# Four graph layers: inputs laid out by the host, one statistics instruction for two blocks, and a subtraction moved to GpSimd

## The diff under test

The host also passes x transposed, `adj` transposed, W0 transposed and the small vectors as columns, and x and the output block by block, so that each partition's part lies together. Layer 0 projects straight from the loaded `xT_in`; ScalarE makes `maskT` from the loaded `adj_in`, and the transposes of x for layer 0 and of the mask go, with the ScalarE copy of the former. The mask product in the scores is one of 256 columns in the place of two of 128. One `bn_stats` reads two blocks element by element in turns, so that its two running statistics are those of the blocks; `bn_aggr` goes, and factors for the variances are folded into later steps. `seen` is kept for two graphs at a time. The subtraction that makes `low` goes from VectorE to GpSimd; the factor UP is now in the normalization of layer 2. `ORDER` and `BANKS` are new, as are the depths of some rings (`xT_in` 3, `fxT` 9 to 7).

```diff
-                    sp.dma_start(adj_in(u)[:, :, :], adj_blocks[u]).then_inc(fast_adj_in[u % (ADJ * H)], 16)
+                        sp.wait_ge(fast_act[(n - ADJ) % K], at("act", "mask", u - ADJ * H))
+                    sp.dma_start(adj_in(u)[:, :, :], adj_turned[u]).then_inc(fast_adj_in[u % (ADJ * H)], 16)
...
+            def load_xT(l, n, k):
+                for u in graphs(n):
+                    if n >= XT_IN:
+                        sp.wait_ge(fast_pe[(n - XT_IN) % K], at("pe", "h0", u - XT_IN * H))
+                    sp.dma_start(xT_in(u)[:, :], x_turned[u]).then_inc(fast_xT_in[u % (XT_IN * H)], 16)
...
+            def low_part(l, n, k):      # GpSimd
+                for u in graphs(n):
+                    pool.wait_ge(fast_act[k], at("act", "high", u))
+                    nc.gpsimd.tensor_tensor(lo(u)[:, :, :], xs(u)[:, :, :], hi(u)[:, :, :], ALU.subtract).then_inc(fast_pool[k], 1)
...
-                    nc.scalar.activation(maskT(u)[:, :, :], place("maskT", u).bitcast(BF16).rearrange("p (b n) -> p b n", b=NB), ACT.Identity,
-                                         bias=1.0, scale=-1.0).then_inc(fast_act[k], 1)
+                    act.wait_ge(fast_adj_in[u % (ADJ * H)], loaded(u, ADJ))
+                    nc.scalar.copy(maskT(u)[:, :, :], adj_in(u)[:, :, :]).then_inc(fast_act[k], 1)
...
-            def low_part(l, n, k):      # VectorE
-                for u in graphs(n):
-                    dve.wait_ge(fast_act[k], at("act", "high", u))
-                    nc.vector.scalar_tensor_tensor(out=lo(u)[:, :, :], in0=xs(u)[:, :, :], scalar=UP, in1=hi(u)[:, :, :],
-                                                   op0=ALU.mult, op1=ALU.subtract).then_inc(fast_dve[k], 1)
...
+                nc.vector.tensor_tensor(seen[:, :, :, :], seen[:, :, :, :], raw_pair(n).bitcast(I32), ALU.bitwise_or).then_inc(seen_step, 1)
...
-                    for b in range(NB):
-                        last = nc.vector.bn_stats(fstats[:, u, b, :], fres(u)[:, b, :])
-                    last.then_inc(fast_dve[k], 1)
-
-            def moments(l, n, k):
+                    nc.vector.bn_stats(fstats[:, u, :, :].rearrange("p b k -> p (b k)"), fres(u)[:, :, :].rearrange("p b d -> p d b")).then_inc(fast_dve[k], 1)
...
-                nc.vector.memset(wait_carrier[:, k:k + 1], 0.0)
-                for u in graphs(n):
-                    for b in range(NB):
-                        last = nc.vector.bn_aggr(fmv[:, u, b, :], fstats[:, u, b, :])
-                    last.then_inc(fast_dve[k], 1)
...
-            def transposed_mask(l, n, k):      # TensorE
...
-                            last = nc.tensor.transpose(view[:, c, b * P:(b + 1) * P], raw(u)[:, b, c * P:(c + 1) * P], ident_bf[:, :])
...
                     for b in range(NB):
-                        last = nc.tensor.matmul(place(f"h{l}", u)[:, b * HC:(b + 1) * HC], fxT(u)[:, b * P:(b + 1) * P], w_fast[:, int(l), :],
+                        last = nc.tensor.matmul(place(f"h{l}", u)[:, b * HC:(b + 1) * HC], (xT_in if l == "0" else fxT)(u)[:, b * P:(b + 1) * P], w_fast[:, int(l), :],
...
-                        for b in range(NB):
-                            last = nc.tensor.matmul(place("score", u)[:, c * N + b * P:c * N + (b + 1) * P], raw(u)[:, b, c * P:(c + 1) * P], minus_big[:, :],
-                                                    start=False, stop=b == NB - 1)
+                        last = nc.tensor.matmul(place("score", u)[:, c * N:(c + 1) * N], minus_big[:, :], raw(u)[:, c, :], start=False, stop=True)
```

More of the change, by code:

```diff
@@ L1 @@
+import math
 from contextlib import ExitStack
@@ L168 @@
 BANKS = {
[14 rows of a table removed]
-}
-WHOLE = tuple(n + l for n in ("dT", "top", "gains", "logits", "peak", "dmax", "shift", "rsum", "rinv", "var", "center", "pow") for l in "0123") + ("fscale",)
-PHASES = {"maskT": 1, "xT0": 1, "h0": H, "rows0": 1, "out0": H, "xT1": 1, "h1": H, "rows1": 1, "out1": H,
[12 rows of a table added]
+}
+WHOLE = tuple(n + l for n in ("dT", "top", "gains", "logits", "peak", "dmax", "shift", "rsum", "rinv", "var", "center", "pow") for l in "0123") + ("fscale", "seen")
+PHASES = {"h0": H, "rows0": 1, "out0": H, "xT1": 1, "h1": H, "rows1": 1, "out1": H,
           "xT2": 1, "score": H, "out2": 1, "agg": 1, "out3": 1}
@@ L221, in counts @@
     return found, value
+UP_SQUARE = UP * UP
 COUNTS = {"pe": counts("pe"), "act": counts("act"), "dve": counts("dve", apart=("seen",)), "pool": counts("pool")}
@@ L255, with res_gnn_kernel @@
 HELD_BEFORE = holders()
-def res_gnn_kernel(nc, x, adj, W0, a_src0, a_dst0, W1, a1, a2_0, a2_1, a2_2, a2_3, bias2, adj3, W3, bias3, out):
+def res_gnn_kernel(nc, x, adj, W0, a_src0, a_dst0, W1, a1, a2_0, a2_1, a2_2, a2_3, bias2, adj3, W3, bias3, x_laid, x_turned, adj_turned, W0_turned, vector_columns, out):
     B, N, D = x.shape
@@ L284, in res_gnn_kernel @@
         w_nat = sb("w_nat", [P, 2, D])
-        a_row = sb("a_row", [4, P])
-        a_col = sb("a_col", [P, 2, 2])
+        columns = sb("columns", [P, 8])
         a_rep = sb("a_rep", [P, 2, P])
@@ L294, in res_gnn_kernel @@
         wd_rep = sb("wd_rep", [P, 2, P])
-        a2 = sb("a2", [P, 4])
+        a_col = columns[:, 0:4].rearrange("p (l k) -> p l k", l=2)
+        a2 = columns[:, 4:8]
         w3 = sb("w3", [P, R, D])
         bias = sb("bias", [P, 2, NB, D])
+        bias_up = sb("bias_up", [P, NB, D])
         banks = bank("banks", [P, 8, 512])
@@ L312, in res_gnn_kernel @@
         ps_xw = banks[:, 6:8, :]
-        ps_w = [banks[:, 6, 0:HC], banks[:, 7, 0:HC]]
+        ps_w = banks[:, 7, 0:HC]
+        ps_c = banks[:, 6, 0:2]
         def ring(name, depth, shape, dt=F32):
@@ L323, in res_gnn_kernel @@
         adj_in = ring("adj_in", ADJ, [P, NB, N], I32)
-        raw = ring("raw", RAW, [P, NB, N], BF16)
+        xT_in = ring("xT_in", XT_IN, [P, N])
+        raw_all = sb("raw_all", [P, RAW * H, NB, N], BF16)
         maskT = ring("maskT", MASK, [P, NB, N], BF16)
@@ L342, in res_gnn_kernel @@
         fscale = sb("fscale", [P, B, NB])
-        fstats = sb("fstats", [P, B, NB, 6])
-        fmv = sb("fmv", [P, B, NB, 2])
+        fstats = sb("fstats", [P, B, NB, 3])
         fcenter = sb("fcenter", [P, B, NB])
@@ L347, in res_gnn_kernel, with raw, raw_pair @@
         frstd = sb("frstd", [P, 4, B, NB])
+        def raw(u):
+            return raw_all[:, u % (RAW * H), :, :]
+        def raw_pair(n):
+            return raw_all[:, n % RAW * H:n % RAW * H + H, :, :]
         def vals(u):
@@ L386, in res_gnn_kernel @@
         rstd = sb("rstd", [P, NB])
-        seen = sb("seen", [P, NB, N // 2], I32)
-        seen_off = sb("seen_off", [P, NB, N // 2], I32)
-        seen_bad = sb("seen_bad", [P, NB, N // 2])
+        seen = sb("seen", [P, H, NB, N // 2], I32)
+        seen_off = sb("seen_off", [P, H, NB, N // 2], I32)
+        seen_bad = sb("seen_bad", [P, H, NB, N // 2])
         bad = sb("bad", [P, 9])
@@ L398, in res_gnn_kernel @@
         w1_in = sem("w1_in")
-        vectors_in = sem("vectors_in")
-        a_col_made = sem("a_col_made")
-        a_col_set = sem("a_col_set")
+        columns_in = sem("columns_in")
+        w0_turned_in = sem("w0_turned_in")
         weights_in = sem("weights_in")
         fast_adj_in = [sem(f"fast_adj_in_{u}") for u in range(ADJ * H)]
+        fast_xT_in = [sem(f"fast_xT_in_{u}") for u in range(XT_IN * H)]
         fast_x_in = [sem(f"fast_x_in_{u}") for u in range(X_IN * H)]
@@ L422, in res_gnn_kernel @@
         bias_cen_set = sem("bias_cen_set")
+        bias_up_set = sem("bias_up_set")
         a_rep_set = sem("a_rep_set")
@@ L438, in res_gnn_kernel @@
             loads.append((bias[:, k, :, :], bb.rearrange("(a c d) -> a c d", a=1, c=1).to_broadcast([P, NB, D])))
-        VECTORS = 16 * 3
         WEIGHTS = 16 * len(loads)
         assert TEAMS * H == B
+        LOADS_AFTER = 9
         def slot(n):
@@ L462, in load_x @@
                         sp.wait_ge(fast_dve[(n - X_IN) % K], at("dve", "res0", u - X_IN * H))
[L463 removed]
+                    sp.dma_start(x_in(u)[:, :, :], x_laid[u]).then_inc(fast_x_in[u % (X_IN * H)], 16)
+            def load_xT(l, n, k):
[3 more added lines that the diff above has]
+                    sp.dma_start(xT_in(u)[:, :], x_turned[u]).then_inc(fast_xT_in[u % (XT_IN * H)], 16)
             def store(l, n, k):
@@ L467, in store @@
                     sp.wait_ge(fast_act[k], at("act", "norm3", u))
-                    sp.dma_start(out_blocks[u], xs(u)[:, :, :]).then_inc(fast_stored[n % XS], 16)
-            steps = {"adj": load_adj, "x": load_x, "store": store}
+                    sp.dma_start(out[u], xs(u)[:, :, :]).then_inc(fast_stored[n % XS], 16)
+            steps = {"adj": load_adj, "x": load_x, "xT": load_xT, "store": store}
             for place_in_order, (step, l, n) in enumerate(order("sp")):
-                if place_in_order == 4:
+                if place_in_order == LOADS_AFTER:
                     for dst, src in loads:
@@ L481, in load @@
                 def load(g):
```

(184 more changed lines are left out.)

11 lines of the change are left out of this document (1 added, 10 removed), and 208 rows, old and new, of tables (BANKS, ORDER).

## The program it belongs to

```python
x = LN(x + softmax(mask(leaky(s_src + s_dst), adj)) @ h)      # layer 0, h = x @ W0.T
x = LN(x + softmax(mask(leaky(f_i + f_j), adj)) @ Wh)         # layer 1, Wh = x @ W1.T
x = LN(x + sigmoid(where(adj == 1, leaky((x * a0) @ x.T), -max)) @ x + bias)   # layer 2
x = LN(x + (adj == 1) @ x @ weight[0] + bias)                 # layer 3 (relations 2 to 4 do not occur)
```

## The kernel as it stood

| | before |
|---|---|
| profiled execution | 306.1 us |
| its span in the trace | 304.3 us |
| TensorE (PE) busy | 260.4 us (86%), 2089 instructions |
| VectorE (DVE) busy | 273.3 us (90%), 1412 instructions |
| ScalarE (ACT) busy | 238.0 us (78%), 692 instructions |
| GpSimd (POOL) busy | 120.9 us (40%), 135 instructions |
| DMA, mean over the span | 59 GB/s, 17.92 MB |

### Its profile

How to read it: one execution, slowest core, us unless ns; L and a number is a source line. 1 busy time by engine, 2 the same in 40 slices (tenths; PEclk the granted TensorE clock), 3 DMA queues, 4 the chain that set the end, 5 groups by cost and what they waited for, 6 DMA issues and landing times.

```text
span 304.3 us, 7127 instructions
## 1 busy us (share of the span) xinstructions
PE 260.4 (86%) x2089; PEld 232.9 (77%) x2089; DVE 273.3 (90%) x1412; ACT 238.0 (78%) x692; POOL 120.9 (40%) x135
## 2 busy tenths in 40 slices
PE   1889979899998999889978979999899878888750
PEld 1778868799888899689878878799798767776640
DVE  2459999999999999999989989999999999997980
ACT  1245734988989759998978996795899987999871
POOL 0001102504355123454554633423354575296850
PEclk9999999999999999979999979999999999999995
DMA  7797512113012230041321010111001000201122
GB/s 212 72 251 208 175 44 69 30 34 107 0 38 70 71 103 3 1 140 37 107 69 38 0 34 4 34 37 38 0 2 37 0 3 0 54 17 37 37 78 64
DMA packets 28096, 17.92 MB, mean 59 GB/s; under 512 B 2196, under 2 KB 28056, under 8 KB 28056
## 3 DMA queue, kind: packets, MB, share of 16 engines
q1 hardware_dynamic: 27760, 17.31, 20.6%
q10 hardware_dynamic: 296, 0.13, 0.2%
HBM read 13.24 MB, written 4.19 MB: 57 GB/s over the span
## 4 chain that ended last, share of the span: by engine, by line
DVE 46%; PE 20%; ACT 16%; issue 6%; DMA 4%; POOL 3%; SPq 2%; DVEq 0%; ACTq 0%
DVE fstats L799 8%; PE banks L1082 8%; DVE wgt_all L748 8%; DVE fres L791 7%; DMA adj_in<-in_adj 4%; DVE fres L785 4%; ACT xs L612 4%; DVE fmv L807 3%; DVE wgt_all L755 2%; POOL frstd L517 2%; PE banks L1039 2%; DVE seen L707 2%; PE banks L1047 2%; ACT xs L609 2%; DVE fxTa L760 2%
## 5 line engine op out<-in xcount | busy, mean ns | idle before, releaser
L517 POOL TENSOR_TENSOR frstd<-fvar,minus_half 128x4 f32<-128x4 f32 x64 | 71.1, 1117 | 134.8 <-DVE fvar L816 108.9
L513 POOL TENSOR_TENSOR xb<-xs,bias 128x256 f32<-128x256 f32 x64 | 49.6, 789 | 40.9 <-ACT xs L609 27.7
L1082 PE MATMUL banks<-vals_all,wgt_all 128*128 128x129 f32 x512 | 62.4, 276 | 0.3 <-DVE wgt_all L748 0.3
L1082 PEld LDWEIGHTS banks<-vals_all,wgt_all 128*128 128x128 f32 x512 | 59.3, 191 | 0.9 <-issue 0.8
L748 DVE SCALAR_TENSOR_TENSOR wgt_all<-banks,gain,maskT 128x256 f32<-128x256 f32 x128 | 52.6, 474 | 2.9 <-PE banks L1039 2.7
L799 DVE BATCH_NORM_STATS2 fstats<-fres 128x6 f32<-128x128 f32 x256 | 54.7, 277 | 0.0
L612 ACT ACTIVATE xs<-fres,frstd 128x128 f32<-128x128 f32 x128 | 41.0, 405 | 10.8 <-POOL frstd L517 10.4
L551 ACT COPY fxT<-banks 128x256 f32<-128x256 f32 x96 | 31.3, 398 | 11.4 <-PE banks L1011 11.3
L1047 PE MATMUL banks<-fxT,fxTa 128*128 128x256 f32 x128 | 38.6, 402 | 1.9 <-ACT fxTa L578 1.9
L1021 PE MATMUL banks<-w_fast,fxT 128*128 128x130 f32 x256 | 36.1, 286 | 1.8 <-ACT fxT L551 0.7
L1021 PEld LDWEIGHTS banks<-w_fast,fxT 128*128 128x128 f32 x256 | 32.4, 198 | 3.0 <-issue 1.2
(11 more groups left out here) (93 smaller groups left out, 476.5 us busy)
## 6 DMA issues: line engine op xcount, KB each, us to landing
adj_in<-in_adj SPq DMA_DIRECT2D x32, 256.0 KB, 3.5
x_in<-in_x SPq DMA_DIRECT2D x32, 128.0 KB, 2.3
out<-xs SPq DMA_DIRECT2D x32, 128.0 KB, 1.9
w<-in_L_gnn_weight SPq DMA_DIRECT2D x1, 256.0 KB, 3.6
bias<-in_L_gnn_bias SPq DMA_DIRECT2D x2, 128.0 KB, 9.9
w_nat<-in_L_gnn_W ACTq DMA_DIRECT2D x2, 64.0 KB, 3.2
a<-in_L_gnn_a SPq DMA_DIRECT2D x4, 0.5 KB, 3.6
a_row<-in_L_gnn_a_src ACTq DMA_DIRECT2D x1, 0.5 KB
```

Source lines behind the costliest of these rows:

```text
L513: nc.gpsimd.tensor_tensor(xb(u)[:, :, :], xs(u)[:, :, :], bias[:, int(l) - 2, :, :], ALU.add).then_inc(fast_pool[k], 1)
L517: nc.gpsimd.tensor_tensor(frstd[:, int(l), slot(n), :], fvar[:, int(l), slot(n), :], minus_half[:, :, :], ALU.pow).then_inc(fast_pool[k], 1)
L1082: last = nc.tensor.matmul(place(f"out{l}", u)[:, b * width:(b + 1) * width], wgt(u)[:, c, b * P:(b + 1) * P], (vals if l in "01" else xs)( ...
```

## Expected

The prediction took VectorE to set the old pace and TensorE, with ScalarE close behind, to limit the changed kernel: TensorE's 235 us plus 33 us of fill, drain and waits gave 268 us, 8 times in 10 between 257 and 281.

## On the chip

Faster: a run takes 11.4% less time than it did.

The changed kernel takes 271.07 us (median of 4 runs, 270.01 to 273.21) against 306.08 us; the ratio is 0.886, 95% interval 0.879 to 0.893. That is 35 us faster, and 3 us above the forecast of 268.

The account below looks back on a forecast made before the run.

Parts of the forecast that it names:

- VectorE set the pace before: Mid-run in the old kernel: VectorE busy 49.09 of 50 us, TensorE 46.92, ScalarE 45.18, so work taken from VectorE counts.
- What leaves VectorE: VectorE's work: about 55 us leave its 273.3, ending near 218 us.
- The gain of the statistics: VectorE: 256 statistics at about 214 ns (54.7 us) become 128 at 330 to 350 ns, some 43 us; 12 go.
- The aggregation's 23.6 us: VectorE: the aggregation goes entirely, taking 23.6 us of work with it.
- the low part's 13.8: VectorE: the low part's subtraction goes to GpSimd, taking 13.8 us off VectorE.
- The small memsets: VectorE: with the halved count of "seen" instructions, they bring the total leaving VectorE to about 55 us.
- TensorE is then the limit: After the change: TensorE at about 235 us bounds the kernel, ScalarE close behind near 227, VectorE at 218.
- The sums for TensorE and ScalarE: TensorE 260.4 to about 235 (transposes 11.1 and 10.8, mask products perhaps 3); ScalarE loses 10.4, ending near 227 us.
- The idle time beside the busiest engine: Span over the busiest engine's work (fill, drain, waits): 31 us before, 33 us kept for the changed kernel.
- The fill: Start of the run: input that needs no transposing shortens it by perhaps 3 us.
- The rival, that the new lists would fit badly: New order, late GpSimd: TensorE and ScalarE stall at every hop, about 312 us; slower by over 1% given 0.03.
- The move to GpSimd: Low part: 13.8 us leave VectorE; GpSimd gets 32 subtractions, roughly 146 us, one more hop before each gather.

## Looking back

### Why the time came out near the forecast, and which steps of it were wrong

**The main cause.** The kernel is 35 us faster because VectorE, which sets the pace, has 33.0 us less work (273.3 to 240.3 us), and because the step lists were rebuilt so that it stays as busy as before (90%; idle 31.0 us before, 28.0 after). Both were needed, and each brought a like part. With the two-block statistics undone alone the changed kernel took 292.18 us: 26.3 us more work on VectorE, 21 us more time. With the old lists and banks under all of the new code except the subtraction's move, it took 293.31 us (ratio to the kernel before 0.953), where the same code with the new lists took 275.53 (0.901). Taken in this order, the changes of the code bring 4.7% of the time or 14 us, the new lists and banks 5.2% or 16 us (18 between the medians), and the subtraction's move to GpSimd 1.5% or 5 us; in another order the shares may differ.

**That VectorE set the pace before: right against TensorE, but with less room than was thought.** The prediction read this from VectorE's 49.09 busy us of 50. The host-laid inputs alone, which take 256 matmuls from TensorE and 32 copies from ScalarE and nothing from VectorE, left the old kernel where it was (ratio 0.997, 0.994 to 1.001; in its profile the start was held up by loads, but between 60 and 250 us VectorE was as busy as before, 184.2 for 184.1 us). The one statistics instruction for two blocks alone took 21 us of work from VectorE, and the old kernel became 7 us shorter (299.42 us, ratio 0.976).

**What leaves VectorE: the step that failed.** The prediction took 55 us off VectorE's 273.3 and came to 218; 33.0 went, and 240.3 are left. Its terms were too large. The gain of the statistics was put at 12 us and measures 6.8: it was right that one over 256 elements takes 330 to 350 ns (335), but one over 128 costs 194 ns, not the 214 that busy time over count had given. The aggregation's 23.6 us of group time was worth 19.5 and the low part's 13.8 was worth 12.5, as instructions overlap their neighbours. The small memsets stood wholly in such overlap, so that of some 5.6 us for them and the halved count of `seen` 3.2 are left. And a term was missing: what stayed on VectorE became longer. Shift, variance, scale and centre took 5.5 us more, of which 4.1 us lie in single instructions that ended together with an instruction of the busier GpSimd; everything else took 3.5 us more.

By the Trainium skill, page "VectorE: DVE Perf Modes", section on the TRN2 errata, a VectorE instruction from SBUF to SBUF costs 58 cycles and one for each element at 0.96 GHz where no faster mode applies; an estimate from it is 194 ns for 128 elements and 327 ns for 256. The traces agree for the time from the end of one instruction to the end of the next (194 and 335 ns), the statistics' reading of two blocks by turns included; the duration of one in the trace is longer (277 and 415 ns).

**That TensorE is then the limit: wrong.** It follows from the 218. TensorE's own work came to 234.8 us for a forecast of 235, but VectorE stayed 5.5 us above it. With 128 matmuls left out, the mask product and half of layer 3's gather, the kernel took 271.38 us, no less than with them (271.07).

**The sums for TensorE and ScalarE: right in part by luck.** Counted from the end of the instruction before, the transposes of mask and x were worth 9.3 and 8.6 us on TensorE, not 11.1 and 10.8, and the wider mask product 0.1 and not 3. The gap was filled by 5.4 us that the forecast had not counted, from the step that spreads `top` (a transpose for a matmul), and by 2 us in the other groups. On ScalarE the copies were worth 8.8 us, not 10.4, and the mask cast took 0.6 us more, but four loads of its function tables fewer, of 1.28 us each, gave 5.1 us, so that it came to 224.7 for 227.

**The idle time beside the busiest engine: 33 us forecast, 28.0 found.** The forecast added it to TensorE's 235; the sum that holds is VectorE's 240.3 + 28.0 = 268.3, the span. The two errors, 5.3 us too little work and 5 us too much waiting, cancel, and the 3 us by which the forecast missed are the time beyond the span (270.16 us for a span of 268.3) and the spread of the runs. So it was luck that the number came out nearly right: the sum's main term was the wrong engine's.

**The fill: right.** In the first 60 us VectorE idles 10.6 us (60 less 12.21 busy up to 20 us and 37.18 after) in place of 13.7 (60 less 7.77 and 38.51); about 3 us were forecast.

**The rival, that the new lists would fit badly: did not come about; the opposite was underrated.** The prediction let the lists only do harm, up to a time of 312 us. They and the banks are worth 16 to 18 us: without them VectorE idles 44.9 us in place of 25.1, and waits 20.1 us in place of 2.2 for TensorE's rows and sums, for sigmoids and for loads. The old kernel with the joint statistics alone shows the same: 21 us less work for VectorE, 7 us less time, and 46.0 us idle.

**The move to GpSimd: right in sign.** It frees VectorE of 8.4 us, not of the 13.8 that were forecast, and brings 4.5 us: with the subtraction back on VectorE the kernel took 275.53 us.

### What to carry to other kernels

When several engines share a static list of steps, work taken from the pacing engine may be paid out in full only once the list is rebuilt for the new durations: here the same code was worth 5% with the old lists and 10% with the new ones. Before naming the next limit, count each group of the pacing engine from the end of the instruction before it, not by its group's busy time, or the engine looks lighter than it will be. And test the named limit by taking work off it: if nothing moves, it was not the limit.
